# Bias rows split into two fp32r parts, and x beside adj_t in one transfer per graph

**Profile.** How to read it: one execution, slowest core, us unless ns; L and a number is a source line. 1 busy time by engine, 2 the same in 40 slices (tenths; PEclk the granted TensorE clock), 3 DMA queues, 4 the chain that set the end, 5 groups by cost and what they waited for, 6 DMA issues and landing times.

```text
span 110.5 us, 1496 instructions; the slowest of 8 cores (107.7 to 110.5 us)
## 1 busy us (share of the span) xinstructions
PE 85.3 (77%) x504; PEld 72.1 (65%) x504; DVE 78.7 (71%) x226; ACT 49.3 (45%) x108; POOL 46.4 (42%) x63
## 2 busy tenths in 40 slices
PE   1861399589679919998798789799999999999100
PEld 1740386448535915955497799689999999889000
DVE  5103729866989999888549999847760499788991
ACT  0411027525429629383999523769800333332400
POOL 7017002725399932729999639304500002002221
PEclk9999859999999998599999999999999999999955
DMA  2989998000000000000000000000000000100102
GB/s 43 222 246 238 371 337 308 28 0 9 0 0 0 0 0 3 0 0 3 0 6 0 0 0 0 0 0 6 0 0 0 0 0 9 47 0 4 43 0 95
DMA packets 2464, 5.57 MB, mean 50 GB/s; under 512 B 276, under 2 KB 1044, under 8 KB 2328
## 3 DMA queue, kind: packets, MB, share of 16 engines
q1 hardware_dynamic: 2016, 4.85, 14.4%
q10 hardware_dynamic: 440, 0.62, 2.2%
HBM read 4.95 MB, written 0.52 MB: 50 GB/s over the span
## 4 chain that ended last, share of the span: by engine, by line
DVE 38%; PE 32%; ACT 8%; issue 7%; DMA 7%; POOL 5%; POOLq 1%; DVEq 0%
PE bank L1212 10%; PE bank L1255 9%; DMA bias_raw<-in_bias_rows 7%; POOL rstd L339 5%; DVE shift L729 4%; ACT room L461 4%; PE bank L1160 3%; PE bank L1042 3%; DVE bn L716 3%; DVE bias_rest L704 2%; PE bank L1028 2%; DVE bias_parts L703 2%; DVE room L745 2%; DVE stats L720 2%; DVE bias_parts L705 2%
## 5 line engine op out<-in xcount | busy, mean ns | idle before, releaser
L339 POOL TENSOR_TENSOR rstd<-var_eps,minus_half 128x2 f32<-128x2 f32 x12 | 8.7, 728 | 23.3 <-DVE var_eps L723 23.1
L1212 PE MATMUL bank<-conv_h,w_hi 128*128 128x256 f32 x52 | 15.1, 291 | 1.2 <-DVE conv_l L814 1.2
L1212 PE MATMUL bank<-conv_l,w_hi 128*128 128x256 f32 x52 | 14.7, 283 | 0.0
L1212 PE MATMUL bank<-conv_h,w_lo 128*128 128x256 f32 x52 | 14.7, 283 | 0.0
L345 POOL TENSOR_TENSOR rstd<-var_eps,minus_half 128x2 f32<-128x2 f32 (+1 forms) x5 | 3.2, 640 | 26.1 <-DVE var_eps L922 26.1
L311 POOL TENSOR_TENSOR w_lo<-w_raw,w_hi 128x384 fp32r<-128x384 f32 (+1 forms) x13 | 12.8, 1009 | 1.2 <-ACT w_hi L566 1.2
L1212 PEld LDWEIGHTS bank<-conv_h,w_hi 128*128 128x128 f32 x52 | 9.8, 189 | 1.7 <-DVE conv_l L814 1.6
L1212 PEld LDWEIGHTS bank<-conv_h,w_lo 128*128 128x128 f32 x52 | 9.8, 189 | 0.0
L1212 PEld LDWEIGHTS bank<-conv_l,w_hi 128*128 128x128 f32 x52 | 9.8, 189 | 0.0
L1028 PE MATMUL bank<-bias_parts,part_rows 96*128 96x512 bf16 x14 | 5.6, 402 | 4.0 <-DVE bias_parts L707 4.0
L729 DVE SCALAR_TENSOR_TENSOR shift<-stats,rstd 128x2 f32<-128x2 f32 x6 | 6.0, 992 | 2.0 <-POOL rstd L339 2.0
(11 more groups left out here) (152 smaller groups left out, 246.0 us busy)
## 6 DMA issues: line engine op xcount, KB each, us to landing
w_raw<-in_w_split SPq DMA_DIRECT2D x1, 1280.0 KB, 14.7
adjt<-in_adj_t SPq DMA_DIRECT2D x4, 256.0 KB, 6.5
adj<-in_adj SPq DMA_DIRECT2D x2, 512.0 KB, 10.9
w_raw<-in_w_split SPq DMA_DIRECT2D x1, 576.0 KB, 15.4
x_in<-in_x ACTq DMA_DIRECT2D x2, 256.0 KB, 7.7
out_x<-room SPq DMA_DIRECT2D x3, 128.0 KB, 1.7
w_vec<-in_w_full SPq DMA_DIRECT2D x1, 320.0 KB, 9.0
out_x<-room SPq DMA_DIRECT2D x2, 64.0 KB, 1.5
```

The lines of the kernel that those rows point to most:

```text
L339: pool.tensor_tensor(p.rstd[:, n, graph_tiles(g)], p.var_eps[:, n, graph_tiles(g)], minus_half[:, 0:tiles], ALU.pow).then_inc(sem(f"rstd{n ...
L1212: op = pe.matmul(out.rearrange("p (g n) -> p g n", g=2), block_of(wp, w), part[which][:, :, k:k + half], start=(at == 0 and n == 0), stop= ...
```

**Old kernel.**

| what | value |
|---|---|
| time, median of 3 runs | 111.6 us (111.33 to 112.16) |
| the profiled execution's own time | 112.25 us |
| its span, slowest core | 110.5 us (cores: 107.7 to 110.5) |
| mean granted TensorE clock, cores | 0.936 to 0.957 |
| PE / DVE / ACT / POOL busy | 77% / 71% / 45% / 42% of the span |
| chain that ended last | DVE 38%, PE 32%, ACT 8%, issue 7%, DMA 7%, POOL 5% |
| wait of DVE for the bias rows (line 703) | 6.7 us of idle time |
| ACT, one f32 to fp32r copy of up to 128x384 (line 566) | 494 ns mean of 13 |
| PE, one bias matmul 128x512 (line 1028) | 402 ns mean of 14 |

**Reference program.**

```python
# x (32, 256, 128), adj (32, 256, 256), nodemask (32, 256), all f32 but the mask
x = ln(x + prelu(adj @ (x @ W) + bias))                         # layer 0: GCN, bias b0
x = ln(x + relu(((1 + eps) * x + adj @ x) @ W1 + b1) @ W2 + b2)  # layer 1: GIN, bias b2
p = softmax(where(mask, ((x @ Wa) @ x.T) * adj, -1e30))
x = ln(x + p @ x)                                               # layer 2: attention
...                                       # layer 3: convolution branch, 17 taps: x_conv
s = x @ w_se.T + b_se
A = exp(-dist(s, s)) * adj
msg = relu(x @ w_msg.T + b_msg)                                 # bias b_msg
gi = concat(x_conv, A @ msg) @ w_ih.T + b_ih                    # three gates r, z, n
gh = x @ w_hh.T + b_hh
r, z = sigmoid(gi_r + gh_r), sigmoid(gi_z + gh_z)
x = ln(x + (1 - z) * tanh(gi_n + r * gh_n) + z * x)
```

**Patch.** The bias rows are laid out in seven blocks of 128 columns on four partitions (0, 32, 64, 96). HBM holds each row twice, so that two partitions get the input-side biases and the hidden-side ones, and the other two get the same again; matmul against a matrix of ones sums all partitions. ScalarE rounds all to fp32r; DVE subtracts this from the f32 values on partitions 64 to 127 only, so the first two rows are the high parts and the last two the low parts. The sum of input-side and hidden-side r and z biases is left to the same matmul. Both batches are made at the start of ScalarE's and DVE's programs. x and adj_t lie side by side in HBM, and SyncE's queue brings both in one transfer per graph; ScalarE's queue brings the first weights, the bias rows and the mask.

```diff
-                self.x_in = own("x_in", [P, blocks, P])
-                self.adjt = own("adjt", [P, blocks, nodes])
+                self.both = own("both", [P, 2, tiles * (P + nodes)])
+                self.x_in = self.both[:, :, 0:tiles * P]
+                self.adjt = self.both[:, :, tiles * P:tiles * (P + nodes)].rearrange("p g (t n) -> p g t n", n=nodes)
...
 # SyncE
-            load_adjt(a, 0)
-            load_adjt(a, 1)
-            load_adjt(b, 0)
-            load_adjt(b, 1)
+            load_graph(a, 0)     # sp.dma_start(p.both[:, g, :], x_adj_t_d[p.k][:, g, :])
+            load_graph(a, 1)
+            load_graph(b, 0)
+            load_graph(b, 1)
...
 # ScalarE
             def load_bias():

                 act.wait_ge(sem("zero_bias"), 1)
-                act.dma_start(bias_raw[0:FEATS:GROUPS[1], :, :], bias_rows.rearrange("(o r) c -> o r c", o=1)
-                              .broadcast_to([len(GROUPS), len(BIAS_ROWS), P])).then_inc(sem("bias_in"), 16)
+                act.dma_start(bias_in[0:P:P // 4, :, :], bias_rows.rearrange("r (k c) -> r k c", c=P))\
+                    .then_inc(sem("bias_in"), 16)
+
+            def high_bias(lo, hi):
+
+                if lo == 0:
+                    act.wait_ge(sem("bias_in"), 16)
+                act.activation(bias_hl[:, lo:hi, :], bias_in[:, lo:hi, :], ACT.Copy).then_inc(sem("bias_high"), 1)
...
-            load_x(a)
             load_w_full()
             load_bias()
-            load_x(b)
             load_mask()
+            high_bias(0, GATE_BIAS)
+            high_bias(GATE_BIAS, BIAS_BLOCKS)
             copy_u0(a, 0)
...
 # DVE
-            def bias_in_parts(lo, hi, first):
...
-                then(dve.tensor_copy(bias_parts[:, at, :], bias_raw[:, at, :]), 1)
-                then(dve.tensor_tensor(bias_rest[two, at, :], bias_raw[two, at, :], bias_parts[two, at, :], ALU.subtract), 2)
-                then(dve.tensor_copy(bias_parts[two, at, :], bias_rest[two, at, :]), 3)
-                then(dve.tensor_tensor(bias_rest[one, at, :], bias_rest[one, at, :], bias_parts[one, at, :], ALU.subtract), 4)
-                dve.tensor_copy(bias_parts[one, at, :], bias_rest[one, at, :]).then_inc(sem("bias_parts"), 1)
+            def low_bias(lo, hi):
+
+                dve.wait_ge(sem("bias_high"), 1 if lo == 0 else 2)
+                rest = slice(P // 2, P)
+                dve.tensor_tensor(bias_hl[rest, lo:hi, :], bias_in[rest, lo:hi, :], bias_hl[rest, lo:hi, :].bitcast(F32),
+                                  ALU.subtract).then_inc(sem("bias_parts"), 1)
...
             zero_bias()
             selecting_rows()
-            bias_in_parts(0, GATE_BIAS, True)
+            low_bias(0, GATE_BIAS)
+            low_bias(GATE_BIAS, BIAS_BLOCKS)
...
             shift1(a)
-            bias_in_parts(GATE_BIAS, SUMMED_ROWS, False)
             weigh_scores(a, 0)
...
 # PE
             def add_bias(bank, at, count, repeat):

                 out = bank.rearrange("p (r k) -> p r k", r=repeat)
-                row = bias_parts[:, at:at + count, :].rearrange("p k c -> p (k c)").unsqueeze(1)
-                pe.matmul(out, part_rows[:, :], row.broadcast_to([FEATS, repeat, count * P]), start=True, stop=False,
+                row = bias_hl[:, at:at + count, :].rearrange("p k c -> p (k c)").unsqueeze(1)
+                pe.matmul(out, ones[:, :], row.broadcast_to([P, repeat, count * P]), start=True, stop=False,
                           skip_group_check=True)
...
             def layer0_nodes(p):

-                pe.wait_ge(sem(f"x_in_{p.k}"), 16)
                 for g in range(2):
-                    pe.wait_ge(sem(f"adjt_in{g}_{p.k}"), 16)
-                    weigh_nodes(p.bank[:, 2 * g, 0:nodes], p.x_in, p.adjt, g).then_inc(sem("u0_ps"), 1)
+                    pe.wait_ge(sem(f"graph_in{g}_{p.k}"), 16)
+                    for t in range(tiles):
+                        op = pe.matmul(p.bank[:, 2 * g, 0:nodes], p.x_in[:, g, t * P:(t + 1) * P], p.adjt[:, g, t, :],
+                                       start=(t == 0), stop=(t == tiles - 1))
+                    op.then_inc(sem("u0_ps"), 1)
...
 # host
+    none = np.zeros(ch, f32)
+    bias_rows = np.stack(2 * [
+        np.concatenate([v["L0_gnn_bias"], v["L1_gnn_b2"], v["L3_gnn_b_msg"], gate["ih_n"], gate["ih_r"], gate["ih_z"], none]),
+        np.concatenate([none, none, none, none, gate["hh_r"], gate["hh_z"], gate["hh_n"]])])
```

More of the change, by code:

```diff
@@ L29 @@
 VEC_ROOM = 32
-BIAS_ROWS = ["b0", "b2", "b_msg", "ih_n", "ih_r", "ih_z", "hh_n", "hh_r", "hh_z"]
-SUMMED_ROWS = 7
+SMALL_BIAS = {"b0": 0, "b2": 1, "b_msg": 2}
 GATE_BIAS = 3
+BIAS_BLOCKS = 7
 FACTORS = {"right0": ((1, 0), (1, 0), (0, 1)), "right1": ((0, 1), (1, 0), (0, 1)),
@@ L48, with adjacency_block_kernel @@
 FULL_BLOCKS = 6
-def adjacency_block_kernel(nc, x, adj, adj_t, mask, bias_rows, w_full, w_split, out):
-    pairs, ch = x.shape[0], P
+def adjacency_block_kernel(nc, x_adj_t, adj, mask, bias_rows, w_full, w_split, out):
+    pairs, ch = x_adj_t.shape[0], P
     graphs, nodes = mask.shape
@@ L75, in split_until @@
         return 1 + max(n for n, (lo, hi) in enumerate(CHUNKS) if hi <= parts[part][1] and lo >= parts[part][0])
-    x_d = x.rearrange("k p (b c) -> k p b c", c=P)
+    x_adj_t_d = x_adj_t.rearrange("k p (g c) -> k p g c", g=2)
     adj_d = adj.rearrange("k p (b m) -> k p b m", m=nodes)
-    adj_t_d = adj_t.rearrange("k p (b n) -> k p b n", n=nodes)
     mask_d = mask.rearrange("(o g) n -> o (g n)", o=1)
@@ L102, in by_parity, with by_graph @@
             return t.rearrange("p (g n r) -> p g n r", g=2, r=2)
+        def by_graph(t):
+            return t.rearrange("p (g n) -> p g n", g=2)
         def graph(g):
@@ L117, in adjacency_block_kernel @@
         w_lo = sb("w_lo", [P, n_split * P], F32R)
-        bias_raw = sb("bias_raw", [FEATS, len(BIAS_ROWS), P])
-        bias_rest = sb("bias_rest", [GROUPS[2], SUMMED_ROWS, P])
-        bias_parts = sb("bias_parts", [FEATS, SUMMED_ROWS, P], BF16)
+        bias_in = sb("bias_in", [P, BIAS_BLOCKS, P])
+        bias_hl = sb("bias_hl", [P, BIAS_BLOCKS, P], F32R)
         ident = sb("ident", [P, P])
         self_diag = sb("self_diag", [P, P])
-        part_rows = sb("part_rows", [FEATS, P], BF16)
+        ones = sb("ones", [P, P], F32R)
         far_row = sb("far_row", [P, P], BF16)
@@ L180, in __init__ @@
                 self.hc = own("hc", [P, 2, half + pad, 2])
-                self.diffs = [t.rearrange("p k c -> p (k c)")[:, 0:2 * (half + pad)].rearrange("p (g n) -> p g n", g=2)
-                              for t in (self.x_in[:, :, :], self.spare[:, :, :])]
+                self.diffs = [self.both[:, :, 0:half + pad],
+                              self.spare[:, :, :].rearrange("p k c -> p (k c)")[:, 0:2 * (half + pad)]
+                              .rearrange("p (g n) -> p g n", g=2)]
                 self.conv_h = [own(f"conv_h{n}", [P, 2, half + pad], F32R) for n in range(3)]
@@ L225, in _, with load_graph @@
         def _(sp):
-            def load_adjt(p, g):
-                sp.dma_start(p.adjt[:, graph_tiles(g), :], adj_t_d[p.k][:, graph_tiles(g), :])\
-                    .then_inc(sem(f"adjt_in{g}_{p.k}"), 16)
+            def load_graph(p, g):
+                sp.dma_start(p.both[:, g, :], x_adj_t_d[p.k][:, g, :]).then_inc(sem(f"graph_in{g}_{p.k}"), 16)
             def load_adj(p):
@@ L327, in diagonal @@
                 for g in range(2):
-                    pool.wait_ge(sem(f"adjt_in{g}_{p.k}"), 16)
-                by_graph = p.adjt[:, :, :].rearrange("p (g t) n -> p g t n", g=2)
+                    pool.wait_ge(sem(f"graph_in{g}_{p.k}"), 16)
                 self_by_graph = p.adj_self[:, :, :].rearrange("p (g t) n -> p g t n", g=2)
                 for t in range(tiles):
-                    op = pool.tensor_tensor(self_by_graph[:, :, t, :], by_graph[:, :, t, t * P:(t + 1) * P],
+                    op = pool.tensor_tensor(self_by_graph[:, :, t, :], p.adjt[:, :, t, t * P:(t + 1) * P],
                                             self_diag[:, :].unsqueeze(1).broadcast_to([P, 2, P]), ALU.add)
@@ L415, in _ @@
         def _(act):
-            def load_x(p):
-                act.dma_start(p.x_in[:, :, :], x_d[p.k]).then_inc(sem(f"x_in_{p.k}"), 16)
             def load_w_full():
@@ L662, in zero_bias @@
             def zero_bias():
-                dve.memset(bias_raw[:, :, :], 0.0).then_inc(sem("zero_bias"), 1)
+                dve.memset(bias_in[:, :, :], 0.0).then_inc(sem("zero_bias"), 1)
             def selecting_rows():
-                dve.memset(part_rows[:, :], 0.0)
                 dve.memset(far_row[:, :], 0.0)
@@ L670, in selecting_rows @@
                 dve.wait_ge(sem("zero_rows"), 1)
-                for row in GROUPS:
-                    dve.memset(part_rows[row:row + 1, :], 1.0)
+                dve.memset(ones[:, :].bitcast(F32), 1.0)
                 dve.memset(far_row[0:1, :], FAR)
@@ L744, in residual0 @@
                 dve.wait_ge(sem("relu0"), p.n)
```

(31 more changed lines are left out.)

**Forecast.** Where the change acts, latency was taken to bound the kernel, not a busy engine. Gains of 3.3 us at the start and 2.6 at the gate biases, less 0.6, took 111.6 us to 106.3, range 104.4 to 109.0.

**Effect.** Faster: a run takes 3.9% less time than it did.

| | before | after |
|---|---|---|
| time, median of 4 runs each | 111.88 us | 107.69 us (107.13 to 107.85) |
| ratio, 95% interval | | 0.961 (0.9536 to 0.9684) |
| the profiled execution's own time / its span | 112.25 / 110.5 us | 107.76 / 106.0 us |
| spans of the eight cores | 107.7 to 110.5 us | 102.9 to 106.0 us |

What follows compares the result with a forecast made beforehand.

Steps and rivals of the forecast that it cites:

- waits on latency in both places: Start of layer 0 and gate biases before the scores: latency bounds the kernel there, not a busy engine; 3.3 and 2.6 us.
- Counted gain: Between shift and scores: without DVE's gate-bias batch the scores' read can start about 3.3 us sooner; 2.6 us counted.
- The start: Layer 0's bias matmul: bias alone holds it back by 3.6 us; earlier rows and fewer DVE steps gain 3.3 us.
- I expect the bias rows by 7 us: ScalarE's queue at the start: with 256 KB of x gone from ahead, rows land by 7 us instead of 10.03.
- A loss that I had put in the wrong place: From about 70 us on: 0.6 us taken off for POOL and ScalarE work that does not move.
- The clock as the cause of the gain: Rival explanation in the experiments: TensorE's granted clock made the gain, so time follows the low stretches; no chance given.

**Why the prediction was right, and where a step of it was wrong.**

The cause of the gain is the shorter bias preparation, in two places: 111.88 us fell to 107.69. With the new bias scheme alone and the old transfers the kernel took 107.35 us (0.960 of before); with the new transfers alone 112.03 us (0.998 of the kernel before measured beside it). The predicted 106.3 us was 1.4 us too low, and inside its range of 104.4 to 109.0.

**The claim that the kernel waits on latency in both places, and not on a busy engine,** was right. DVE's second batch of bias parts ran for 7.2 us (32.64 to 39.83), while the scores were there at 36.4. Counted gain: 2.6 us. On the slowest cores the first exponential came 5.3 us behind the start of the score matmuls before and 2.6 after, so 2.7. Putting six such operations back into the new kernel cost 3.0 us of time; taking the batch out of the old kernel saved 2.0 (1.7 to 2.3). The delay in the trace was sized right; in time the batch is worth 2 to 3 us, with the counted 2.6 between the two runs.

**The start.** The sum had 3.3 us here, for a bias matmul that waits less. The median core's bias matmul came 2.0 us sooner (11.8 to 9.8 us), nearly all of it by the shorter chain from first read to matmul (3.2 us before, 1.3 after). The slowest core's came 2.8 us sooner (12.81 to 10.00): 1.5 by the shorter chain (landing to matmul: 2.8 us before, 1.3 after) and 1.3 by an earlier landing. In time the start is worth 1.3 us by itself (0.4 to 2.3), measured with the second batch put back; the whole gain of 4.2 us less the batch's 2.0 leaves 2.2. So this term was too large.

**The step that failed: "I expect the bias rows by 7 us", because x no longer stands ahead of them on ScalarE's queue.** They were first read at 8.3 us on the median core, 8.5 before, and moving x off their queue did not bring them sooner: with x still ahead of them they were read at 7.8, and with only x moved away at 9.4. The 80 KB of weights ahead of them did come 2.3 us sooner (first read at 5.0 us instead of 7.3), the 14 KB of rows did not. A likely reason, not shown by a run of its own, is that the same DMA engines were busy with SyncE's loads from about 3 to 18 us in either kernel (shares of 0.8 and more on the page). The earlier landing on the slowest core is mostly which core was slowest: over the eight cores the first read lies between 7.7 and 10.1 us before, and 7.6 and 8.9 after.

**A gain that the sum did not have** is clock. The eight channel matmuls behind the first bias matmul took 1.05 us on the median core instead of 1.91, so that the median first relu came 2.8 us sooner and not 2.0.

**A loss that I had put in the wrong place.** I took off 0.6 us for GpSimd's and ScalarE's work that would not move. Nothing was lost there: 69.6 us from the first exponential to the end in both kernels. What was lost was clock, on the core that counts. At the start of the scores the slowest core was ahead of the slowest before by 1.6 us only, after 3.7 us at the first relu. In between it ran at the 1.2 GHz level from about 18 to 25 us, and four matmuls took 3.78 us instead of 1.98.

**Why the total came out near all the same** is in part luck. The median core gained 5.4 us of span (109.3 to 103.9) where 5.3 were forecast, but as 2.0 for the wait at the start (forecast 3.3), 0.8 for the clock there (not forecast) and 2.6 up to the exponentials (forecast 2.6), with nothing taken off (forecast 0.6). The metric is the slowest core. Its span fell by 4.5 us: 2.8 at the bias matmul and 0.9 of clock behind it, 2.1 lost again by the low stretch from 18 us on, 2.7 at the scores, and 0.2 behind them. The Trainium skill (TensorE: Matmul & The Clock Gate, The HAM clock gate) has an idle TensorE fall back to 1.2 GHz. The trace agrees for the slowest core before, whose low stretch from 12.8 us on lay behind 4.0 us of idleness. After the change TensorE had been idle for 1.4 and 0.7 us ahead of its low stretch, and cores 0, 2 and 5, with the same gaps to 0.02 us, kept full clock; why this core fell and they did not, the runs don't settle.

**The clock as the cause of the gain** is not borne out; it is a smaller part of it. With the old batch's work put back, which cost 3.0 us, the scores were read 4.4 us behind the start of their matmuls on every core, whatever its clock. At the start of the old kernel slow channel matmuls cost 0.9 to 1.0 us on six cores, the slowest among them (first relu 2.2 to 2.4 us behind the bias matmul; 1.3 and 1.5 on the other two). Such slow channel matmuls (1.6 to 1.9 us for the eight) were found on five or six of eight cores in the three executions with the old bias scheme and TensorE idle ahead of its first bias matmul, and on one to three in the three with the new scheme. So this part went with the bias scheme too and was not separated from the wait. The low stretch near 43 us, which slowed 16 matmuls from 2.05 to 3.69 us, cost nothing that reached the convolutions: they start 18.2 to 18.7 us behind the first exponential with it and 18.5 without it. Filling TensorE's idle gap at the start with twelve matmuls made the old kernel 1.5 us slower.

**What to carry to other kernels.**

Preparation of small operands is serial work, and what counts is where it stands in each engine's order: six operations on up to 512 columns cost 2 to 3 us because they stood between a producer and its reader. Put such work where the engine waits anyway, and count dependent steps, not bytes. Before changing a queue's order for the sake of a small transfer, look at whether the other queues keep the engines full: here moving 256 KB from ahead of the rows to the other queue brought nothing. And since the slowest of eight cores sets the time, its own stretches of low clock count: here it gained 4.5 us where the median core gained 5.4.

**What the runs showed of the hardware.**

DVE and GpSimd operations took longer beside each other. The same operations of the first bias batch, on core 0 of the kernel with the new loads only, where GpSimd was through with its work, and on core 0 of the kernel before, where it was not:

```profile
7.71 1.41 POOL L334 TENSOR_TENSOR adj_self<-both,self_diag 128x256 f32<-128x256 f32 x2 [2.19 <-DMA both<-in_x_adj_t]
9.35 0.36 DVE L700 CAST bias_parts<-bias_raw 96x384 bf16<-96x384 f32 x1 [6.00 <-DMA bias_raw<-in_bias_rows]
9.74 0.55 DVE L701 TENSOR_TENSOR bias_rest<-bias_raw,bias_parts 64x384 f32<-64x384 f32 x1
```

```profile
7.87 1.52 POOL L332 TENSOR_TENSOR adj_self<-adjt,self_diag 128x256 f32<-128x256 f32 x2
7.88 0.94 DVE L703 CAST bias_parts<-bias_raw 96x384 bf16<-96x384 f32 x1 [4.53 <-DMA bias_raw<-in_bias_rows]
8.85 0.96 DVE L704 TENSOR_TENSOR bias_rest<-bias_raw,bias_parts 64x384 f32<-64x384 f32 x1
```

The cast took 0.94 us instead of 0.36, the subtraction 0.96 instead of 0.55. Scaled from 384 to 512 columns, the undisturbed operations and the 0.41 us addition would make the second batch some 3.3 us long, an estimate; with GpSimd busy throughout it took 7.2, and GpSimd's own operations there took 2.93, 1.73 and 2.31 us where they take 2.49, 1.27 and 1.69 after the change. A tiny operation can be as long as the one of GpSimd beside it: in the kernel after, this shift of 128x2 ends just behind GpSimd's addition, and the same operation took 0.67 us at 16.43 us, beside a GpSimd operation of about 0.7:

```profile
23.14 1.26 POOL L322 TENSOR_TENSOR adj<-adj,far 128x512 f32<-128x512 f32 x1
23.21 1.21 DVE L716 SCALAR_TENSOR_TENSOR shift<-stats,rstd 128x2 f32<-128x2 f32 x1 [0.80 <-POOL rstd L340]
```

The Trainium skill (Advanced Engine Details and Errata, VectorE Performance Modes) says that the second port of VectorE is shared with GpSimd, and that GpSimd's instructions and VectorE's in a two-port mode block each other. By its table a cast has such a mode and a tensor_tensor has none. The trace agrees on the cast, and GpSimd lost time as well; but the subtraction, a tensor_tensor, was slowed too (0.96 instead of 0.55 us). Which port they met at, no row shows.
